# Two reordered attention stages, other banks for one pair of scores, and expert tiles issued one at a time

## Chip, cores and metric

The kernel runs on all 8 cores of one Trainium2 chip. Each core works on 2 of the 16 images and nothing passes between the cores. The metric is the device time of the slowest core in microseconds: the median of 3 runs is 144.34 us (144.22 to 144.40).

## What is computed

The reference, cut to its steps (x is 16 images of 96 channels, 16 by 16 pixels):

```python
x = row_lstm_conv(x)                  # 16 rows, one after the other, with skip projection
x = x + mix(group_norm(x))            # two 16x16 products of reflections
t = tokens(x)                         # 256 tokens of 96 values for each image
t = t + attention_1(layer_norm(t))    # 6 heads of 16, causal
t = t + experts_1(layer_norm(t))      # 4 experts, the best 2 by gate, 96 -> 384 -> 96, GELU
t = t + attention_2(layer_norm(t))
t = t + experts_2(layer_norm(t))
return image(t)
```

An expert layer computes all 4 experts for all tokens, 4 x 384 hidden values in 12 tiles of 128, and adds each expert's output with its gate (zero for those not chosen). The kernel holds nearly all matrix products to float32 accuracy by splitting operands into a high and a low part and adding three products.

## The kernel before

Everything is written out by hand, one instruction stream for each engine with semaphores between them, so the order in which a stream's calls stand is the order in which they are issued, and an instruction that waits holds all behind it on its engine. The two images of a core are the batches `b` 0 and 1 (b0, b1), the two attention and expert layers `l` 0 and 1 (l0, l1). While one batch does its experts, the other finishes its attention.

The eight banks of PSUM are split: `own_bank(b, k)` is bank 4b + k. Tokens and gates use k = 0, projected queries and keys 1 to 3, scores pairwise 0 and 1, 2 and 3, 0 and 1, values 2, shift and heads 3, hidden tiles 1 and 2 (`HIDDEN`), expert outputs 3 and 0 (`Y`).

An attention, for one batch:
- `project_qk` (L699 to L703) gives queries and keys of one of three pairs of heads; ScalarE rounds them (`round_qk`, L442), VectorE forms the low parts (`split_qk`, L1189).
- `scores` (L737 to L746) gives scores that serve for the maximum alone; VectorE takes it (`reduce_scores`, L1196) and `make_shift` (L1203, L1204) lays it out. `transpose_shift` (L755) and ScalarE's `copy_shift` (L453) bring it to where it can be subtracted.
- `shifted_scores` (L776 to L792) computes the scores again, transposed: products (L776, L778, L785) and at the end the subtraction of the maximum (L792). ScalarE takes the exponential (`exp`, L457).
- `project_v` (L720 to L722) and `copy_v` (L448) give values; `weighted_values` (L801, twice, three heads each) multiplies them; `copy_pv` (L462), `transpose_pv` (L811), `normalise_heads` (L1209, L1213), `transpose_heads` (L817), `copy_heads` (L467), `project_heads` (L823) and `add_attention` (L1220) finish.

Then the layer norm (`norm_stats`, `rstd` on GpSimd at L336, `norm_apply` L1173), `transpose_tokens` (L687), `round_here` or `round_tokens` (high part, on VectorE L1179 or ScalarE L433) and `split_tokens` (low part, L1184) lead to the experts. `start_experts` issues hidden tile 0 (`expert_hidden`, L848, L849, L852, the last one on the low part), the gate's product (L832, L834) and hidden tile 1. After that hidden tiles come two at a time into the two halves of one bank, followed by two outputs (`expert_out`, L867, with a bias product L863 ahead of each expert's first). ScalarE's `gelu` (L474) waits for both tiles of a pair. The gates are a chain of 17 short VectorE steps (L1241 to L1265) with one power on GpSimd (L342). `add_expert` (L1281) adds an expert's output to the tokens.

`keep_warm` (L544) issues products of zeros that nobody reads. VectorE also prepares low parts of weights (`low_part`, L1031 to L1035) and the split bias of the experts (`round_b2` L1054, `split_b2` L1059) between its other steps.

Of the kernel before, what the change touches and what calls it, by code (L numbers as in the profile page):

```python
# [15 lines left out]
B = BATCH // NCORES  # L16
T = H * W
# [55 lines left out]
def build(nc, x_d, lstm_d, const_d, vecs_d, att_d, ffn_d, out_d):  # L73
    ctx = ExitStack()
    with ctx:
# [106 lines left out]
        act_h = sb("act_h", [128, B, 4, T])  # L182
# [85 lines left out]
        def shifted_bank(b, j, a):  # L268
            return own_bank(0, HIDDEN[a]) if b and j == NJ - 1 else own_bank(b, SCORES[j][a])
# [4 lines left out]

        def hidden_out(b, i):
            at, half = (i, 0) if i < 2 else ((i // 2 - 1) % 2, i % 2)
            return own_bank(b, HIDDEN[at])[:, half * T:(half + 1) * T]

# [79 lines left out]
        def _(act):  # L358
# [110 lines left out]
            def gelu(l, b, i):  # L469
                e = NI * l + i  # L470
                act.wait_ge(h_mm[b], e + 1 if i < 2 else NI * l + i // 2 * 2 + 2)
                if e >= 4:
                    act.wait_ge(y_mm[b], e - 3)
                nc.scalar.activation(act_h[:, b, i % 4, :], hidden_out(b, i), ACT.Gelu,  # L474
                                     bias=part(ffn_w[l], FFN_AT, "b1")[:, i:i + 1]).then_inc(gelu_done[b], 1)
# [5 lines left out]
            for l in range(LAYERS):  # L481
# [18 lines left out]
                for h in range(NH):  # L500
                    exp(l, 1, h)
                load_table(2 * l + 2, ACT.Gelu)
                act.wait_ge(ffn_loaded[l], 16)
                for i in range(NI):
                    gelu(l, 0, i)
                    if i == 0:
                        copy_pv(l, 1)
# [12 lines left out]
                if l + 1 < LAYERS:  # L520
                    load_table(2 * l + 3, ACT.Exp)
                    copy_v(l + 1, 0)
                    copy_shift(l + 1, 0)
                    for h in range(NH):
                        exp(l + 1, 0, h)
                        if h == 3:
                            round_tokens(2 * l + 2, 1)
# [10 lines left out]
        def _(pe):  # L538
# [219 lines left out]
            def shifted_scores(l, b, j):  # L758

                pe.wait_ge(s_max[b], NJ * (l + 1))  # L760
# [4 lines left out]
                if j == 2 and b:  # L765
                    pe.wait_ge(exp_done[0], NH * (l + 1))
                    pe.wait_ge(pv_copied[0], l + 1)
# [12 lines left out]
                for half_block in range(2):  # L780
                    for a in range(2):
# [5 lines left out]
                           skip_group_check=True)  # L787
                if j == 0:
                    pe.wait_ge(shiftT_copied[b], l + 1)
                for a in range(2):  # L790
# [47 lines left out]
            def expert_hidden(l, b, i):  # L838
                e = NI * l + i
                cols = slice(b * T, (b + 1) * T)  # L840
                pair = i // 2
                if pair:
                    pe.wait_ge(gelu_done[b], NI * l + max(2 * pair - 2, pair))
# [3 lines left out]
                out = hidden_out(b, i)  # L847
# [6 lines left out]
            def expert_out(l, b, i):  # L854
# [11 lines left out]
                for t in range(TB):  # L866
                    last = mm(out[:, t, :], act_h[:, b, i % 4, t * HALF:(t + 1) * HALF],  # L867
# [19 lines left out]
            for l in range(LAYERS):  # L887
                if l == 0:
# [10 lines left out]
                    shifted_scores(l, 0, 2)  # L899
                    weighted_values(l, 0, 0)  # L900
                    scores(l, 1, 1)
                    weighted_values(l, 0, 1)
                    scores(l, 1, 2)
                    transpose_pv(l, 0)
                    project_v(l, 1)
                    transpose_shift(l, 1)
                    transpose_heads(l, 0)
                    shifted_scores(l, 1, 0)
# [3 lines left out]
                else:  # L912
                    for j in range(NJ):
                        project_qk(l, 1, j)
                    weighted_values(l, 0, 0)
                    scores(l, 1, 0)
                    weighted_values(l, 0, 1)
                    scores(l, 1, 1)
                    transpose_pv(l, 0)
                    scores(l, 1, 2)  # L920
                    project_v(l, 1)
                    transpose_heads(l, 0)
                    keep_warm(HIDDEN[0], 1)
                    transpose_shift(l, 1)
                    project_heads(l, 0)
                    shifted_scores(l, 1, 0)
# [3 lines left out]
                keep_warm(TOK, (4, 1)[l])  # L930
# [7 lines left out]
                weighted_values(l, 1, 1)  # L938
                for i in range(NI):
                    if i == 1:  # L940
# [7 lines left out]
                    if i % 2 == 0 and i + 2 < NI:  # L948
                        expert_hidden(l, 0, i + 2)
                        expert_hidden(l, 0, i + 3)  # L950
# [4 lines left out]
                for i in range(NI):  # L955
                    if l + 1 < LAYERS:
# [5 lines left out]
                        if i in (8, 9, 10):  # L962
                            scores(l + 1, 0, i - 8)
                        if i == 11:
                            project_v(l + 1, 0)
                    if i % 2 == 0 and i + 2 < NI:
                        expert_hidden(l, 1, i + 2)
                        expert_hidden(l, 1, i + 3)
                    expert_out(l, 1, i)
                if l + 1 < LAYERS:  # L970
                    transpose_shift(l + 1, 0)
                    shifted_scores(l + 1, 0, 0)
                    shifted_scores(l + 1, 0, 1)
                    keep_warm(NBANKS + HIDDEN[1], 2)
                    transpose_tokens(2 * l + 2, 1)
                    shifted_scores(l + 1, 0, 2)
# [9 lines left out]
        def _(dve):  # L986
# [69 lines left out]
            def split_b2(l):  # L1056

                dve.wait_ge(b2_rounded, LAYERS)
# [244 lines left out]
            for l in range(LAYERS):  # L1303
                first = 2 * l
                differences, shares, ranks, weights = zip(*(gate_steps(l, b) for b in range(B)))
                if l == 0:
# [5 lines left out]
                    low_part(0, 1, 3)  # L1312
                    reduce_scores(l, 1, 0)
                    reduce_scores(l, 1, 1)
                    reduce_scores(l, 1, 2)
                    make_shift(l, 1)
                    normalise_heads(l, 0)
                    low_part(0, 1, 2)
                    round_b2(0)
                    round_b2(1)  # L1320
                    split_b2(0)
                else:
                    split_tokens(first, 1)
                    for j in range(NJ):
# [7 lines left out]
                norm_stats(first + 1, 0)  # L1332
                norm_apply(first + 1, 0)
# [12 lines left out]
                if l == 0:  # L1346
                    split_b2(1)
# [27 lines left out]
                add_expert(l, 1, 2)  # L1375
                if l + 1 < LAYERS:
# [123 lines left out]
```

## Time and profile before

| what | us |
|---|---|
| median of 3 runs | 144.34 |
| the profiled execution | 144.98 |
| span of its slowest core, 7 (the others 141.7 to 142.4) | 143.2 |
| TensorE busy | 134.8 (94%) |
| TensorE loading weights | 111.5 (78%) |
| VectorE busy | 92.4 (65%) |
| ScalarE busy | 80.1 (56%) |
| GpSimd busy | 19.9 (14%) |

Times on the timeline count from the start of core 7's span. TensorE's matmuls are pipelined: the time from one start to the next is what a product takes from the stream, and its length includes the drain. The attention of l0 runs from about 46 to 68 us, the experts of b0 and b1 in l0 to 98 us, the attention of l1 to 116 us, the experts of l1 to 140 us.

### The profile page before, as it was taken

The numbers are of one execution on the slowest core, as the hardware profiler recorded it, in microseconds if no ns is written. First come the engines' busy times: TensorE is split into PE (matmuls) and PEld (weight loads), VectorE is DVE, ScalarE is ACT, GpSimd is POOL, SyncE is SP. The second block draws the span as 40 slices with busy tenths as digits, with TensorE's granted clock in tenths as the row PEclk, the third lists the DMA queues.
The fourth block names the chain that finished last, engine by engine and source line by source line (L and its number), as shares of the span: only waits on it lengthen the run. The fifth ranks groups of instructions, "written<-read, shape, count | busy, mean of one in ns | idle before, by whom it ended". The sixth has DMA issues, their size and how long they took to land.

```text
span 143.2 us, 3641 instructions; the slowest of 8 cores (141.7 to 143.2 us)
## 1 busy us (share of the span) xinstructions
PE 134.8 (94%) x1417; PEld 111.5 (78%) x1417; DVE 92.4 (65%) x364; ACT 80.1 (56%) x224; POOL 19.9 (14%) x40
## 2 busy tenths in 40 slices
PE   6899999999898999999989999999999998999992
PEld 5577767776565888677789899989677768999991
DVE  3157767758798697594368967798277444843811
ACT  4034647777692748458454455783762765455442
POOL 7812000000013000001311050000100113014000
PEclk9999999999999999999999999999999999999999
DMA  3999991000000000000000000000000000000001
GB/s 82 182 293 310 305 368 52 7 0 5 0 0 0 2 5 0 0 5 0 0 0 5 0 0 2 5 0 2 0 5 0 0 5 0 0 0 5 0 0 55
DMA packets 1632, 6.08 MB, mean 42 GB/s; under 512 B 224, under 2 KB 656, under 8 KB 1360
## 3 DMA queue, kind: packets, MB, share of 16 engines
q1 hardware_dynamic: 1344, 5.58, 12.7%
q10 hardware_dynamic: 272, 0.28, 0.7%
q8 instruction: 11, 0.18, 0.6%
q14 instruction: 5, 0.04, 0.1%
HBM read 5.66 MB, written 0.20 MB: 41 GB/s over the span
## 4 chain that ended last, share of the span: by engine, by line
PE 71%; DVE 15%; ACT 5%; DMA 4%; issue 2%; POOL 1%; DVEq 0%
PE psum L867 14%; PE psum L544 9%; PE psum L848 5%; PE psum L579 5%; PE psum L801 4%; PE psum L852 4%; PE psum L849 4%; DMA image<-in_x 4%; DVE blk_max L1196 3%; PE psum L699 2%; ACT neg_high L442 2%; PE psum L776 2%; PE psum L561 2%; PE psum L737 2%; PE psum L700 1%
## 5 line engine op out<-in xcount | busy, mean ns | idle before, releaser
L544 PE MATMUL psum<-idle 128*128 128x512 f32 (+1 forms) x91 | 29.5, 442 | 1.2 <-DVE idle L991 1.2
L474 ACT ACTIVATE act_h<-psum,ffn_w 128x256 f32<-128x256 f32 x48 | 20.9, 471 | 16.9 <-PE psum L852 16.6
L867 PE MATMUL psum<-ffn_w,act_h 128*128 128x96 f32 x192 | 26.6, 272 | 0.0
L867 PEld LDWEIGHTS psum<-ffn_w,act_h 128*128 128x128 f32 x192 | 24.3, 191 | 0.1
L544 PEld LDWEIGHTS psum<-idle 128*128 128x128 f32 x91 | 16.9, 205 | 5.8 <-issue 1.8
L848 PE MATMUL psum<-xh,w_high 128*128 128x256 f32 x48 | 15.8, 329 | 0.3
L852 PE MATMUL psum<-xl,w_high 128*128 128x256 f32 x48 | 13.8, 287 | 0.2 <-DVE xl L1184 0.2
L336 POOL TENSOR_TENSOR ln_rstd<-ln_var,half_neg 128x2 f32<-128x2 f32 x8 | 5.6, 699 | 59.5 <-DVE ln_var L1168 59.2
L849 PE MATMUL psum<-xh,w_low 128*128 128x256 f32 x48 | 13.4, 280 | 0.0
L579 PEld LDWEIGHTS psum<-hid,lstm_w 112*48 112x48 f32 x240 | 9.4, 124 | 4.8 <-DVE hid L1118 4.4
L1196 DVE TENSOR_REDUCE blk_max<-psum 128x6 f32<-128x768 f32 x12 | 11.3, 952 | 2.7 <-PE psum L746 2.7
L442 ACT ACTIVATE neg_high<-psum,const 112x256 fp32r<-112x256 f32 x24 | 9.5, 477 | 4.3 <-PE psum L703 4.2
L457 ACT ACTIVATE probs_T<-psum 128x384 f32<-128x384 f32 x24 | 9.9, 497 | 3.3 <-PE psum L792 3.3
L579 PE MATMUL psum<-hid,lstm_w 112*48 112x32 f32 x240 | 11.2, 211 | 0.7 <-issue 0.3
L1281 DVE SCALAR_TENSOR_TENSOR tok<-psum,gate,tok 128x96 f32<-128x96 f32 x28 | 7.6, 313 | 5.1 <-PE psum L867 4.7
L1189 DVE TENSOR_TENSOR qk_split<-psum,neg_high 112x512 fp32r<-112x512 f32 x12 | 8.1, 689 | 4.0 <-ACT neg_high L442 3.8
L848 PEld LDWEIGHTS psum<-xh,w_high 128*128 128x128 f32 x48 | 9.1, 190 | 1.6 <-issue 1.5
L852 PEld LDWEIGHTS psum<-xl,w_high 128*128 128x128 f32 x48 | 9.0, 188 | 0.6 <-DVE xl L1184 0.4
L849 PEld LDWEIGHTS psum<-xh,w_low 128*128 128x128 f32 x48 | 9.1, 190 | 0.0
L342 POOL TENSOR_TENSOR g_exp<-euler,g_diff 128x8 f32<-128x8 f32 x4 | 6.5, 1636 | 18.4 <-DVE g_diff L1244 18.4
L384 ACT ACTIVATE zero_gf<-psum 112x32 f32<-112x32 f32 x16 | 3.2, 200 | 9.6 <-PE psum L579 5.9
L579 PE MATMUL psum<-hid,ws_mid 112*48 112x32 f32 x120 | 7.9, 209 | 0.0
(182 smaller groups left out, 282.5 us busy)
## 6 DMA issues: line engine op xcount, KB each, us to landing
ffn_w<-in_ffn SPq DMA_DIRECT2D x2, 1544.0 KB, 16.8
att_w<-in_att SPq DMA_DIRECT2D x2, 432.0 KB, 12.3
const<-in_const SPq DMA_DIRECT2D x1, 761.5 KB, 8.1
lstm_w<-in_lstm SPq DMA_DIRECT2D x1, 252.4 KB, 6.0
lstm_w<-in_lstm SPq DMA_DIRECT2D x1, 252.0 KB, 4.4
image<-in_x ACTq DMA_DIRECT2D x1, 192.0 KB, 5.4
out<-out_sb SPq DMA_DIRECT2D x1, 96.0 KB, 1.7
ws_mid<-in_lstm SPq DMA_DIRECT2D x1, 48.0 KB, 5.8
```

What stands on the lines that cost most here:

```text
L442: last = nc.scalar.activation(neg_high[:, b, j, a, :], own_bank(b, QK[j])[0:GM, a * T:(a + 1) * T], ACT.Copy, scale=neg)
L457: nc.scalar.activation(probs_T[:, b, h, :], shifted_bank(b, h // 2, h % 2)[:, 0:3 * HALF], ACT.Exp, scale=QK_SCALE[l]).then_inc(exp_done[b ...
L474: nc.scalar.activation(act_h[:, b, i % 4, :], hidden_out(b, i), ACT.Gelu, bias=part(ffn_w[l], FFN_AT, "b1")[:, i:i + 1]).then_inc(gelu_don ...
L544: mm(bank[at][:, 0:n], idle[:, 0:HALF], idle[:, 0:n], start=True, stop=True)
L579: last = mm(gate_out(r, q)[:, :, 0, :], taps[tap][:, q, :], hid[:, r, :, tap:tap + W], start=False, stop=tap == 2, skip_group_check=True)
L848: mm(out, w1_high[l][:, w], xh[:, cols], start=True, stop=False)
L849: mm(out, w1_low[l][:, w], xh[:, cols], start=False, stop=False)
L852: mm(out, w1_high[l][:, w], xl[:, cols], start=False, stop=True).then_inc(h_mm[b], 1)
L867: last = mm(out[:, t, :], act_h[:, b, i % 4, t * HALF:(t + 1) * HALF], part(ffn_w[l], FFN_AT, "w2")[:, i * C:(i + 1) * C], start=False, st ...
L1189: tt(qk_split[:, b, j, :, :].rearrange("p a t -> p (a t)"), own_bank(b, QK[j])[0:GM, :], neg_high[:, b, j, :, :].rearrange("p a t -> p (a ...
L1196: nc.vector.tensor_reduce(blk_max[:, b, 2 * j:2 * j + 2, :], pair, AX.X, ALU.max).then_inc(s_max[b], 1)
L1281: last = stt((last_tok if final else tok)[:, at, :], out[:, t, :], gate_scalar[:, at, e, :], tok[:, at, :], ALU.mult, ALU.add)
```

## The change

It touches four things.

1. `shifted_scores` is cut in two, `shifted_products` and `subtract_shift`. For b1 the first pair (j = 0) goes into banks 0 and 1, after all exponentials of b0, and its products no longer wait for the maximum; the third pair goes into banks 4 and 5 in place of 1 and 2.
2. TensorE's order in both attentions. In l0 the scores of b1 come one place earlier, the products of its first pair stand ahead of `transpose_heads` of b0, and both weighted values and the transposes of b1 stand ahead of `transpose_tokens`, with `copy_pv` ahead of the table load on ScalarE. In l1 the first weighted values of b0 stand ahead of the projections of b1, and `transpose_shift` of b1 behind `project_heads` of b0. At the end of the experts of l0, `project_v` moves behind `transpose_shift`, scores come earlier, and the second token transposes follow the third shifted pair. Five products of `keep_warm` go.
3. Experts tile by tile: hidden tile, output, hidden tile, output; each tile has a whole bank's first half to itself and waits for the activation two tiles before; three activation buffers in place of four.
4. VectorE's order: each `round_b2` and `split_b2` near its use, `low_part` of four places moved, the tokens of b1 in l1 rounded on VectorE instead of ScalarE, the score reductions of l1 ahead of an expert's sum.

```diff
         def shifted_bank(b, j, a):
-            return own_bank(0, HIDDEN[a]) if b and j == NJ - 1 else own_bank(b, SCORES[j][a])
+            return own_bank(0 if j == 0 else b, SCORES[j][a])
...
-                act.wait_ge(h_mm[b], e + 1 if i < 2 else NI * l + i // 2 * 2 + 2)
-                if e >= 4:
-                    act.wait_ge(y_mm[b], e - 3)
-                nc.scalar.activation(act_h[:, b, i % 4, :], hidden_out(b, i), ACT.Gelu,
+                act.wait_ge(h_mm[b], e + 1)
+                if e >= 3:
+                    act.wait_ge(y_mm[b], e - 2)
+                nc.scalar.activation(act_h[:, b, i % 3, :], own_bank(b, HIDDEN[i % 2])[:, 0:T], ACT.Gelu,
...
                     exp(l, 1, h)
+                if l == 0:
+                    copy_pv(l, 1)
                 load_table(2 * l + 2, ACT.Gelu)
...
-                    if i == 0:
+                    if i == 0 and l:
                         copy_pv(l, 1)
...
+                    copy_shift(l + 1, 0)
                     copy_v(l + 1, 0)
-                    copy_shift(l + 1, 0)
                     for h in range(NH):
                         exp(l + 1, 0, h)
-                        if h == 3:
-                            round_tokens(2 * l + 2, 1)
...
             def shifted_scores(l, b, j):
-
-                pe.wait_ge(s_max[b], NJ * (l + 1))
+                shifted_products(l, b, j)
+                subtract_shift(l, b, j)
+
+            def shifted_products(l, b, j):
+
+                if j == 0 and b:
+                    pe.wait_ge(exp_done[0], NH * (l + 1))
+                else:
+                    pe.wait_ge(s_max[b], NJ * (l + 1))
...
-                if j == 2 and b:
-                    pe.wait_ge(exp_done[0], NH * (l + 1))
-                    pe.wait_ge(pv_copied[0], l + 1)
...
+            def subtract_shift(l, b, j):
                 if j == 0:
                     pe.wait_ge(shiftT_copied[b], l + 1)
+                out = [shifted_bank(b, j, a) for a in range(2)]
...
-                pair = i // 2
-                if pair:
-                    pe.wait_ge(gelu_done[b], NI * l + max(2 * pair - 2, pair))
+                if i >= 2:
+                    pe.wait_ge(gelu_done[b], e - 1)
...
+                    scores(l, 1, 1)
                     weighted_values(l, 0, 0)
-                    scores(l, 1, 1)
+                    scores(l, 1, 2)
                     weighted_values(l, 0, 1)
-                    scores(l, 1, 2)
+                    project_v(l, 1)
                     transpose_pv(l, 0)
-                    project_v(l, 1)
                     transpose_shift(l, 1)
+                    shifted_products(l, 1, 0)
                     transpose_heads(l, 0)
-                    shifted_scores(l, 1, 0)
+                    subtract_shift(l, 1, 0)
                     project_heads(l, 0)
...
-                    weighted_values(l, 0, 0)
+                    weighted_values(l, 0, 1)
                     scores(l, 1, 0)
-                    weighted_values(l, 0, 1)
+                    transpose_pv(l, 0)
                     scores(l, 1, 1)
-                    transpose_pv(l, 0)
                     scores(l, 1, 2)
                     project_v(l, 1)
+                    shifted_products(l, 1, 0)
                     transpose_heads(l, 0)
-                    keep_warm(HIDDEN[0], 1)
+                    project_heads(l, 0)
                     transpose_shift(l, 1)
-                    project_heads(l, 0)
-                    shifted_scores(l, 1, 0)
+                    subtract_shift(l, 1, 0)
...
                 weighted_values(l, 1, 0)
-                keep_warm(TOK, (4, 1)[l])
+                if l == 0:
+                    weighted_values(l, 1, 1)
+                    transpose_pv(l, 1)
+                keep_warm(TOK, (2, 1)[l])
                 transpose_tokens(2 * l + 1, 0)
...
-                weighted_values(l, 1, 1)
+                if l:
+                    weighted_values(l, 1, 1)
                 for i in range(NI):
-                    if i == 1:
+                    if i == 1 and l:
                         transpose_pv(l, 1)
...
-                    if i % 2 == 0 and i + 2 < NI:
+                    if i + 2 < NI:
                         expert_hidden(l, 0, i + 2)
-                        expert_hidden(l, 0, i + 3)
...
-                        if i in (8, 9, 10):
-                            scores(l + 1, 0, i - 8)
-                        if i == 11:
-                            project_v(l + 1, 0)
-                    if i % 2 == 0 and i + 2 < NI:
+                        if i == 8:
+                            scores(l + 1, 0, 0)
+                    if i + 2 < NI:
                         expert_hidden(l, 1, i + 2)
-                        expert_hidden(l, 1, i + 3)
+                    if i in (8, 9) and l + 1 < LAYERS:
+                        scores(l + 1, 0, i - 7)
                     expert_out(l, 1, i)
                 if l + 1 < LAYERS:
                     transpose_shift(l + 1, 0)
+                    project_v(l + 1, 0)
                     shifted_scores(l + 1, 0, 0)
                     shifted_scores(l + 1, 0, 1)
-                    keep_warm(NBANKS + HIDDEN[1], 2)
+                    shifted_scores(l + 1, 0, 2)
                     transpose_tokens(2 * l + 2, 1)
-                    shifted_scores(l + 1, 0, 2)
+                    weighted_values(l + 1, 0, 0)
...
                     low_part(0, 1, 3)
+                    round_b2(0)
                     reduce_scores(l, 1, 0)
                     reduce_scores(l, 1, 1)
+                    low_part(0, 1, 2)
                     reduce_scores(l, 1, 2)
                     make_shift(l, 1)
                     normalise_heads(l, 0)
-                    low_part(0, 1, 2)
-                    round_b2(0)
-                    round_b2(1)
-                    split_b2(0)
                 else:
+                    round_here(first, 1)
                     split_tokens(first, 1)
+                    low_part(1, 1, 3)
...
                 norm_stats(first + 1, 0)
+                if l == 0:
+                    split_b2(0)
                 norm_apply(first + 1, 0)
...
                 if l == 0:
+                    round_b2(1)
                     split_b2(1)
...
                     reduce_scores(l + 1, 0, 0)
-                add_expert(l, 1, 2)
-                if l + 1 < LAYERS:
                     reduce_scores(l + 1, 0, 1)
-                    low_part(1, 1, 3)
                     reduce_scores(l + 1, 0, 2)
                     make_shift(l + 1, 0)
+                add_expert(l, 1, 2)
                 add_expert(l, 1, 3)
```

## Rows read from the trace of the kernel before

**Rows 1.** The page: the chain that ended last, by engine.

```profile
PE 71%; DVE 15%; ACT 5%; DMA 4%; issue 2%; POOL 1%; DVEq 0%
```

**Rows 2.** Stretches: length, busy time of each engine (instructions), granted clock, DMA.

```profile
73.61:82.16 8.55, 8.31 (x74) 8.11 (x72) 7.63 (x32) 4.12 (x10) 0.70 (x1) 1.00 0.01 2
...
139.70:143.20 3.50, 0.89 (x6) 0.35 (x4) 0.54 (x2) 0.88 (x3) 0.00 (x0) 1.00 0.19 56
```

**Rows 3.** Timeline, TensorE, end of l0 attention: start, length, line, tile, count, idle.

```profile
60.58 0.55 PE L811 MATMUL psum<-const,pv_sb 96*128 96x96 f32 x4
...
63.58 0.69 PE L823 MATMUL psum<-att_w,heads_T 97*128 97x96 f32 x4
...
66.45 1.20 PE L544 MATMUL psum<-idle 128*128 128x512 f32 x4
67.49 0.38 PE L687 MATMUL psum<-const,ln_x 128*96 128x128 f32 x2
...
68.48 0.35 PE L848 MATMUL psum<-xh,w_high 128*128 128x256 f32 x1
```

**Rows 4.** Timeline, ScalarE, same stretch.

```profile
59.94 0.59 ACT L462 ACTIVATE pv_sb<-psum 96x512 f32<-96x512 f32 x1 [1.35 <-PE psum L801]
...
62.87 0.38 ACT L467 ACTIVATE heads_T<-psum 96x256 f32<-96x256 f32 x1
...
65.13 1.64 ACT L457 ACTIVATE probs_T<-psum 128x384 f32<-128x384 f32 x4 [0.56 <-PE psum L792]
```

**Rows 5.** Timeline, TensorE, b0's experts in l0 and b1's first tile.

```profile
69.96 0.85 PE L801 MATMUL psum<-probs_T,vals 128*32 128x256 f32 x12
...
73.43 0.42 PE L817 MATMUL psum<-const,heads 128*96 128x128 f32 x2 [0.40 <-DVE heads L1213]
...
82.16 0.38 PE L852 MATMUL psum<-xl,w_high 128*128 128x256 f32 x1 [0.24 <-DVE xl L1184]
```

**Rows 6.** Timeline, VectorE, l0.

```profile
62.87 0.61 DVE L1054 CAST b_high<-ffn_w 2x384 fp32r<-2x384 f32 x2
...
73.29 0.15 DVE L1248 TENSOR_REDUCE g_sum<-g_exp 128x2 f32<-128x8 f32 x1
...
80.56 0.54 DVE L1281 SCALAR_TENSOR_TENSOR tok<-psum,gate,tok 128x96 f32<-128x96 f32 x2
```

**Rows 7.** Timeline, GpSimd, b0's gates in l0.

```profile
70.45 1.64 POOL L342 TENSOR_TENSOR g_exp<-euler,g_diff 128x8 f32<-128x8 f32 x1 [4.07 <-DVE g_diff L1244]
```

**Rows 8.** Timeline, TensorE, experts of l1: one tile with one output, then a pair.

```profile
129.50 0.37 PE L848 MATMUL psum<-xh,w_high 128*128 128x256 f32 x1
...
129.94 0.58 PE L867 MATMUL psum<-ffn_w,act_h 128*128 128x96 f32 x4
130.30 0.36 PE L848 MATMUL psum<-xh,w_high 128*128 128x256 f32 x1
...
133.72 0.36 PE L848 MATMUL psum<-xh,w_high 128*128 128x256 f32 x1
...
134.50 1.03 PE L867 MATMUL psum<-ffn_w,act_h 128*128 128x96 f32 x8
135.31 0.37 PE L848 MATMUL psum<-xh,w_high 128*128 128x256 f32 x1
```

**Rows 9.** Timeline, TensorE, from l0's experts into l1's attention.

```profile
100.41 0.74 PE L544 MATMUL psum<-idle 128*128 128x512 f32 x2
101.42 0.42 PE L687 MATMUL psum<-const,ln_x 128*96 128x128 f32 x2 [0.27 <-DVE ln_x L1173]
...
102.60 0.37 PE L699 MATMUL psum<-xh,qkv_high 128*112 128x256 f32 x1
```

**Rows 10.** Timeline, TensorE, l1 attention: the transposes of b1's shift.

```profile
110.52 0.55 PE L755 MATMUL psum<-const,shift 128*128 128x128 f32 x3 [0.25 <-DVE shift L1204]
```

**Rows 11.** Timeline, ScalarE, l1 attention: the exponentials of b1.

```profile
112.34 2.41 ACT L457 ACTIVATE probs_T<-psum 128x384 f32<-128x384 f32 x6 [0.75 <-PE psum L792]
```

**Rows 12.** Timeline, TensorE, l1: the transposes of b1's heads.

```profile
120.70 0.42 PE L817 MATMUL psum<-const,heads 128*96 128x128 f32 x2 [0.40 <-DVE heads L1213]
```

More of the change, by code:

```diff
@@ L181, in build @@
         ones_r = sb("ones_r", [ROWS, HALF], F32R)
-        act_h = sb("act_h", [128, B, 4, T])
+        act_h = sb("act_h", [128, B, 3, T])
         euler = sb("euler", [128, TILES * NE])
@@ L273, in build @@
         OUT = 1
-        def hidden_out(b, i):
-            at, half = (i, 0) if i < 2 else ((i // 2 - 1) % 2, i % 2)
-            return own_bank(b, HIDDEN[at])[:, half * T:(half + 1) * T]
         OUT_LAST = (1, 2)
@@ L846, in expert_hidden @@
                 w = slice(i * HALF, (i + 1) * HALF)
-                out = hidden_out(b, i)
+                out = own_bank(b, HIDDEN[i % 2])[:, 0:T]
                 mm(out, w1_high[l][:, w], xh[:, cols], start=True, stop=False)
@@ L866, in expert_out @@
                 for t in range(TB):
-                    last = mm(out[:, t, :], act_h[:, b, i % 4, t * HALF:(t + 1) * HALF],
+                    last = mm(out[:, t, :], act_h[:, b, i % 3, t * HALF:(t + 1) * HALF],
                               part(ffn_w[l], FFN_AT, "w2")[:, i * C:(i + 1) * C], start=False, stop=k == NK - 1,
@@ L1056, in split_b2 @@
             def split_b2(l):
-                dve.wait_ge(b2_rounded, LAYERS)
+                dve.wait_ge(b2_rounded, l + 1)
                 stt(b2_split[0:2, l, :, :].rearrange("p e d -> p (e d)"), b2_high[:, l, :].bitcast(F32),
```

## The prediction

> **What bounds the kernel now.** I read the page first. The chain that ended last is mostly TensorE's [rows 1], so a step counts if it moves TensorE's next instruction. Then the table of stretches: between the layer-0 attention and the second batch's experts, VectorE is busy 7.63 of 8.55 us [rows 2], nearly full; elsewhere it has room. Last the timelines of TensorE, ScalarE and VectorE from 59 us on, for the order around each moved line. The kernel has two batches, b0 and b1, and two layers, l0 and l1. In each layer the reader should follow four marks: the transposes of b0's normalised tokens (L687) that open the experts, the first expert product (L848), the low part of b1's first expert tile (L852 at 82.16) and, in l1, the first exponential of b1 (112.34).
>
> **Part 1, l0 attention to the first expert product: 1.48 us later.** Today L687 starts at 67.49 behind one product group of b1 and four fillers. The first expert product follows 0.99 later, at 68.48 [rows 3]. After the change the second group of weighted values (L801) and the transposes of the weighted values (L811) stand ahead of L687, and these need all six exponentials of b1 and ScalarE's copy.
> The early part gains a little. Splitting the first shifted pair into products and subtraction lets the products run before the transposed heads, so the projection of the heads no longer stands behind a whole pair. It is released by the copy of the heads, 62.87 + 0.38 + 0.05 of semaphore time = 63.30, against 63.58 [rows 3, 4]. Everything behind moves 0.28: the last four exponentials, 65.13 to 66.77, end at 66.49 [rows 4].
> From there, in order: 0.06 release, 0.85 for the twelve products L801 [rows 5], 0.06, 0.59 copy [rows 4], 0.05, 0.33 issue time of L811 (of its 0.55 the drain of the last transpose is not waited for) [rows 3], and two fillers at 0.55 (four take 1.04) [rows 3]. Sum 66.49 + 2.49 = 68.98. L687 starts 1.49 later than today; with the same 0.99 the first expert product stands at 69.96, against 68.48. I take 1.48. Bounds: 1.2 if a filler and the copy overlap more, 1.7 if each release costs 0.1. The table load of ScalarE moves behind the copy, ends near 69.5 and is not last: the first activation needs its product, at 70.8.
>
> **Part 2, what the experts' start gets back: 1.5 to 1.9 us of TensorE, under cover.** From the first expert product to the transposes of b1's heads takes 4.95 us today, 68.48 to 73.43 [rows 3, 5]. Three things leave it: the twelve products at 69.96 (0.85 with their drain, 0.78 to the next issue), the transposes L811 (0.33), and the wait for the heads, 0.40 by the row plus some 0.2 of issue [rows 5]. That is 1.5 to 1.9. Alone this would pay for part 1: TensorE would reach b1's first tile 0.0 to 0.4 before today's time.
>
> **Part 3, VectorE becomes last: 0.50 us later at L852.** L852 waits for VectorE's low part of b1's tokens already today, 0.24 by its row [rows 5]. VectorE's chain to it starts with the sum of the gate's powers. Today that is at 73.29 because the heads of b1 are normalised just ahead [rows 6]. After the change the heads are done earlier, and the chain starts when GpSimd has the powers: the power ends 3.61 after the first expert product (70.45 + 1.64 - 68.48) [rows 3, 7], and every step from the one to the other stays; with 0.03 for the release, 69.96 + 3.64 = 73.60, 0.31 later. Behind it the second cast for the experts' bias now stands in this full stretch instead of in the attention: two take 0.61 [rows 6], the split waits for the end of the one, so 0.34. Slack in the chain is only the wait ahead of the expert sum at 80.56, some 0.15 [rows 6]. 0.31 + 0.34 - 0.15 = 0.50: L852 at 82.66. Without its wait TensorE would come to it at 82.16 - 0.24 + 1.48 less the 1.5 to 1.9 of part 2, so at 81.5 to 81.9, and waits about 1 us there: part 2 is lost. Bounds: 0.2 (cast in a gap) to 0.8 (part 1 at its upper end).
>
> **Part 4, the experts tile by tile: 0.** A pair without bias product takes 1.59, 133.72 to 135.31. One tile followed by one output is in the trace too: hidden 129.50 to 129.94 = 0.44, output 129.94 to 130.30 = 0.36, together 0.80, twice 1.60 [rows 8]. The dearer switch from output to hidden occurs twice, but an output behind an output costs as much more. Twenty pairs by 0.01 is 0.2 at most, and the bias products, which now always follow a hidden tile, give about as much back. The extra wait, of hidden tile i+2 on activation i, is on an instruction that was released a hidden tile and two outputs earlier, 1.2 us; behind it on TensorE stands output i, which waits for the same activation, so a late one would be paid once and not twice. Three activation buffers suffice, since output i-3 is issued ahead of hidden tile i.
>
> **Part 5, into l1: -0.07 at its first projection.** The values' projection of b0 moves from before the shift's transposes to behind them, neutral while TensorE is the bound. Ahead of b1's projection at 102.60 come the first weighted values, 0.78; two fillers and a wait for the normalised tokens, 100.41 to 101.42 = 1.01, go [rows 9]. The third shifted pair, now directly behind the second, waits for the second exponential of the pair whose banks it takes; I put 0.16 on that, between 0 and 0.5. Sum 0.78 - 1.01 + 0.16 = -0.07, bounds -0.23 to +0.27.
>
> **Part 6, l1 attention: +0.31.** The weighted values have left, and the reductions run earlier, so the shift is ready near 110.15 instead of before 110.52. But the order is now: products, transposed heads, projection, and only then the shift's transposes. TensorE takes the products (an estimate of 0.5: what part 1's pair has besides its subtraction of some 0.3) ahead of the heads' transposes, then stands for ScalarE's copy (0.38, the length in rows 4) and issues the projection (four products, some 0.45). I get the shift's transposes at 111.0 against 110.52 [rows 10]. Behind them the subtraction alone is left instead of a whole pair, so only about half shows: the first exponential at 112.58 against 112.34 [rows 11], +0.24 with part 5's -0.07 in it, so +0.31 of its own. Bounds -0.2 to +0.6. The first expert product of l1 moves with it.
>
> **Part 7, l1 experts: -0.34.** Here the heads of b1 also hold TensorE, 0.40 by the row [rows 12]. Tile by tile, their source transposes come one hidden tile sooner, 0.33. VectorE has room here, so it stays. Bounds 0 to -0.4.
>
> **Sum.** 0.50 - 0.07 + 0.31 - 0.34 = +0.40. The profiled execution took 144.98, its slowest core 143.2, the rest is outside the program; it stands 0.64 above the median of 144.34. Forecast 145.4 against that execution, and 144.74 against the median: **144.7**, 0.3% slower.
>
> **A rule against it.** Granted clock is 1.00 in every stretch, even in the last, where TensorE is busy 0.89 of 3.50 us [rows 2]; the change takes five fillers out and adds waits of some 0.8 us (for the copy of part 1) and 1 us (part 3). The Trainium skill, "TensorE: Matmul & The Clock Gate", section "HAM oscillation", says that TensorE standing idle long enough between bursts is put back to 1.2 GHz and pays the slow start again. By the row neither wait is longer than one that left the clock up, so the sum holds no clock term; by the rule it would be a rival.
>
> **The rivals.** *Not slower: VectorE does not come last.* If the chain of part 3 ends before TensorE arrives, as it would if the cast and the gate steps fit in gaps, part 2 survives: -0.4 in place of +0.50, with parts 5 to 7 at -0.10 a total of -0.5, 143.9. It decides at 81.5 us: L852 must find its operand there. For it: TensorE rules the chain [rows 1]. Against it: 7.63 of 8.55 busy [rows 2]. Chance 0.19.
> *No difference.* Part 6 is nothing, because the projection finds the heads copied: 0.50 - 0.07 - 0.34 = +0.1, 144.4. For it: the shift is ready sooner. Against it: the copy cannot begin before the transposes that now stand behind the products. Chance 0.25.
> *Switching costs more.* In the pair two hidden tiles take 0.78, 133.72 to 134.50, so the first costs 0.44 and the second 0.34 [rows 8]. If twenty more are dear, with nothing back from the outputs, that is 2.0 more, 146.7. Against it the sum of 0.80 [rows 8]. Chance 0.05.
> *The clock falls* in a wait: no row shows the lower level, so it has no price but lies above my range. Chance 0.04.
>
> **How the numbers follow.** My forecast's own case has 0.47 and spans 144.4 to 145.2. Slower by over 0.2% (0.29 us, about what a measurement of this kernel tells from no change) is 0.47 + 0.05 + 0.04 = 0.56; same 0.25; faster 0.19. The range 143.8 to 145.4 takes in the faster case and the bounds of part 3 and part 6, and leaves out the last two rivals and some of the upper tail.
>
> **What would show it.** L687 near 69.0 and L848 near 70.0; L852 of b1's first tile late, with a wait of about 1 us on VectorE; tile plus output 0.80; the shift's transposes of b1 in l1 behind the projection, and the first exponential there at about +0.7 on today's clock; the heads' wait at 120.70 halved. I am wrong if L852 waits under 0.4, if a tile with its output takes over 0.85, or if the l1 attention gets shorter.

## The result and the profile after

149.91 us median (148.73 to 151.06) against 144.37 for the kernel before on the same chip: ratio 1.035, 95% interval 1.028 to 1.042. The forecast was 144.7, at most 145.4. The profiled execution took 150.07, its slowest core is now core 1. Medians here and below are of all executions, while ratios and their intervals leave out those that count as slow, here the one at 151.06.

The page of the changed kernel: span, the TensorE line and the granted clock in 40 slices, the chain.

```profile
span 148.3 us, 3631 instructions; the slowest of 8 cores (144.6 to 148.3 us)
...
PE   6799999999998999988997999999978999999992
...
PEclk9999999999999999999999999999985557999999
...
PE 67%; DVE 15%; ACT 8%; DMA 3%; issue 3%; POOL 2%; DVEq 0%; ACTq 0%
```

The clock line carries the news: about 110 us (108 to 111, by core), in layer 1's attention, TensorE's granted clock falls to half, 1.2 instead of 2.4 GHz. The chain [rows 1] looks as before, since a slower TensorE is still TensorE. By core (span, mean granted clock) the changed kernel shows it on all eight; these are the two ends:

```profile
core 1: 148.3 us, clock 0.953
...
core 3: 144.6 us, clock 0.976
```

Before, every core had 1.000. Broadly, the longer a core stayed at the lower level, the longer it took.

Stretches of core 1 after (length, busy time of TensorE, weight loads, VectorE, ScalarE and GpSimd with their counts, granted clock, DMA):

```profile
106.00:110.00 4.00, 3.59 (x36) 2.86 (x36) 3.68 (x9) 0.33 (x1) 0.00 (x0) 1.00 0.00 0
110.00:114.00 4.00, 2.95 (x18) 2.53 (x17) 1.39 (x7) 1.27 (x4) 0.69 (x1) 0.54 0.00 0
114.00:118.00 4.00, 4.00 (x30) 2.61 (x29) 0.37 (x2) 3.38 (x7) 0.00 (x0) 0.50 0.00 0
118.00:122.00 4.00, 4.00 (x21) 3.09 (x22) 1.50 (x6) 0.80 (x3) 0.39 (x1) 0.50 0.00 0
```

and the same four of core 7 before, each 0.91 later, since its first projection of layer 0 starts 0.91 later:

```profile
106.91:110.91 4.00, 3.64 (x39) 2.86 (x34) 3.27 (x8) 1.22 (x3) 0.00 (x0) 1.00 0.00 0
110.91:114.91 4.00, 3.92 (x52) 3.10 (x50) 1.76 (x8) 3.04 (x8) 0.70 (x1) 1.00 0.00 0
114.91:118.91 4.00, 3.86 (x34) 2.84 (x32) 1.50 (x6) 2.59 (x5) 1.19 (x1) 1.00 0.01 4
118.91:122.91 4.00, 3.60 (x34) 3.43 (x33) 2.58 (x15) 2.17 (x6) 0.44 (x1) 1.00 0.00 0
```

Core 1's clock fell near 110.2. The 4 us ahead of that, and the same 4 us before:

```profile
106.20:110.20 4.00, 3.41 (x36) 2.66 (x34) 3.48 (x8) 0.47 (x2) 0.00 (x0) 1.00 0.00 0
```

```profile
107.11:111.11 4.00, 3.64 (x37) 3.00 (x35) 3.07 (x8) 1.23 (x4) 0.00 (x0) 1.00 0.00 0
```

Ahead of its fall TensorE is busy 3.41 of 4.00 us where it was busy 3.64. From 114 on it is busy without a break, yet gets through 30 and then 21 instructions in 4 us, where core 7 before got through 34 and 34.

To set the steps beside the prediction, every time is counted from the first projection of layer 0, which starts at 46.56 on core 7 before and at 45.65 on core 1 after. TensorE's timeline of core 7 before (that one row), then of core 1 after:

```profile
46.56 0.36 PE L699 MATMUL psum<-xh,qkv_high 128*112 128x256 f32 x1
```

```profile
45.65 0.36 PE L694 MATMUL psum<-xh,qkv_high 128*112 128x256 f32 x1
...
67.15 0.55 PE L813 MATMUL psum<-const,pv_sb 96*128 96x96 f32 x4 [0.70 <-ACT pv_sb L457]
...
68.03 0.38 PE L682 MATMUL psum<-const,ln_x 128*96 128x128 f32 x2
...
69.02 0.36 PE L849 MATMUL psum<-xh,w_high 128*128 128x256 f32 x1
...
75.27 0.36 PE L849 MATMUL psum<-xh,w_high 128*128 128x256 f32 x1
...
75.70 0.58 PE L868 MATMUL psum<-ffn_w,act_h 128*128 128x96 f32 x4
76.06 0.37 PE L849 MATMUL psum<-xh,w_high 128*128 128x256 f32 x1
...
81.73 0.38 PE L853 MATMUL psum<-xl,w_high 128*128 128x256 f32 x1 [1.12 <-DVE xl L1188]
...
102.11 0.37 PE L694 MATMUL psum<-xh,qkv_high 128*112 128x256 f32 x1
...
108.19 0.31 PE L715 MATMUL psum<-qkv_high,xh 128*128 128x96 f32 x1 [0.41 <-DVE blk_max L1200]
...
109.60 0.42 PE L819 MATMUL psum<-const,heads 128*96 128x128 f32 x2
110.49 1.17 PE L825 MATMUL psum<-att_w,heads_T 97*128 97x96 f32 x4 [0.47 <-ACT heads_T L462]
111.45 0.85 PE L750 MATMUL psum<-const,shift 128*128 128x128 f32 x3
...
115.85 1.50 PE L803 MATMUL psum<-probs_T,vals 128*32 128x256 f32 x12
```

Against [rows 3] the tokens' transposes stand 22.38 after the mark instead of 20.93 (+1.45) and the first expert product 23.37 instead of 21.92 (+1.45). b1's first tile against [rows 5]: 36.08 instead of 35.60 (+0.48), with a wait of 1.12. A tile and its output take 0.43 + 0.36 [rows 8]. Layer 1's projection of b1 [rows 9] is 0.42 later. Up to there the prediction's steps hold. Behind 110 us they don't: the weighted values L803 take 1.50 where the same twelve took 0.85 in [rows 5].

### The profile page after: what moved, and what is told of

Read it like the earlier page. It is cut to its first block, busy times and chain, and to the rows that moved or that the text cites. A ratio compares the mean times of both kernels' runs of the same rounds, so it can differ in the third digit from the quotient of the medians.

```text
span 148.3 us, 3631 instructions; the slowest of 8 cores (144.6 to 148.3 us)
## 1 busy us (share of the span) xinstructions
PE 137.6 (93%) x1412; PEld 114.1 (77%) x1412; DVE 92.7 (63%) x365; ACT 82.0 (55%) x223; POOL 20.2 (14%) x40
## 4 chain that ended last, share of the span: by engine, by line
PE 67%; DVE 15%; ACT 8%; DMA 3%; issue 3%; POOL 2%; DVEq 0%; ACTq 0%
PE psum L868 11%; PE psum L539 9%; PE psum L574 5%; PE psum L849 4%; PE psum L803 4%; PE psum L853 3%; DMA lstm_w<-in_lstm 3%; ACT neg_high L437 3%; PE psum L850 3%; PE psum L794 2%; PE psum L775 2%; PE psum L784 2%; ACT probs_T L452 2%; PE psum L825 2%; PE psum L694 1%
## 5 line engine op out<-in xcount | busy, mean ns | idle before, releaser
L469 ACT ACTIVATE act_h<-psum,ffn_w 128x256 f32<-128x256 f32 x48 | 22.7, 475 | 20.4 <-PE psum L853 18.6
L539 PE MATMUL psum<-idle 128*128 128x512 f32 (+1 forms) x86 | 28.1, 444 | 1.2 <-DVE idle L995 1.2
L868 PE MATMUL psum<-ffn_w,act_h 128*128 128x96 f32 x192 | 27.5, 271 | 0.0
L868 PEld LDWEIGHTS psum<-ffn_w,act_h 128*128 128x128 f32 x192 | 24.9, 191 | 0.1
L539 PEld LDWEIGHTS psum<-idle 128*128 128x128 f32 x86 | 16.2, 208 | 5.4 <-issue 1.6
L849 PE MATMUL psum<-xh,w_high 128*128 128x256 f32 x48 | 17.8, 371 | 0.1
L850 PE MATMUL psum<-xh,w_low 128*128 128x256 f32 x48 | 13.9, 289 | 0.0
L853 PEld LDWEIGHTS psum<-xl,w_high 128*128 128x128 f32 x48 | 9.5, 197 | 1.4 <-DVE xl L1188 1.3
L850 PEld LDWEIGHTS psum<-xh,w_low 128*128 128x128 f32 x48 | 9.6, 200 | 0.0
L803 PE MATMUL psum<-probs_T,vals 128*32 128x256 f32 (+1 forms) x96 | 8.1, 381 | 0.3 <-ACT probs_T L452 0.3
```

Of the source, the lines that this page charges most:

```text
L469: nc.scalar.activation(act_h[:, b, i % 3, :], own_bank(b, HIDDEN[i % 2])[:, 0:T], ACT.Gelu, bias=part(ffn_w[l], FFN_AT, "b1")[:, i:i + 1]) ...
L539: mm(bank[at][:, 0:n], idle[:, 0:HALF], idle[:, 0:n], start=True, stop=True)
L803: last = mm(own_bank(b, PV)[VD * j:VD * (j + 1), g * T + k * HALF:(g + 1) * T], vals[:, TB * b + k, h, :], probs_T[:, b, h, k * T:T + k * ...
L849: mm(out, w1_high[l][:, w], xh[:, cols], start=True, stop=False)
L850: mm(out, w1_low[l][:, w], xh[:, cols], start=False, stop=False)
L853: mm(out, w1_high[l][:, w], xl[:, cols], start=False, stop=True).then_inc(h_mm[b], 1)
```

## Experiments

The theory: at TensorE's full clock the change costs what the steps sum to, and the rest is the clock. The rival: the new order itself costs the five microseconds, and the clock is a companion. All ratios are to the kernel before on the same chip.

**Fillers late.** The changed kernel:

```diff
 transpose_heads(l, 0)
+keep_warm(PV, 2)
 project_heads(l, 0)
 transpose_shift(l, 1)
+keep_warm(PV, 2)
 subtract_shift(l, 1, 0)
```

> The changed kernel with two fillers (bank 2 of b0, free by then) in each of the two places in l1's attention where TensorE stands for ScalarE: after the transposes of b0's heads and after the transposes of b1's shift. They fill waits of 0.47 and 0.58 us and so cost at most 0.2 us. Theory A (the whole excess over the forecast is TensorE at the lower clock level, brought about by thinner work in l1's attention): granted clock 1.00 on all cores until the end, 144.7 (144.2 to 145.2). Theory B (the order itself is several us longer, the clock only goes with it): 148 or more.

Measured: 149.22 us, ratio 1.028 (1.018 to 1.037). The clock still fell on seven cores, between 108.3 and 109.5, ahead of the added products, but came back sooner. Core 1 kept it and took 143.0. That core shows the change without the clock; its added products end in the waits for ScalarE, as the heads' projection starts 0.06 after ScalarE's copy ends at 110.30 (TensorE and, last, ScalarE's exponentials of b1):

```profile
45.51 0.36 PE L694 MATMUL psum<-xh,qkv_high 128*112 128x256 f32 x1
...
101.97 0.37 PE L694 MATMUL psum<-xh,qkv_high 128*112 128x256 f32 x1
...
108.06 0.31 PE L715 MATMUL psum<-qkv_high,xh 128*128 128x96 f32 x1 [0.41 <-DVE blk_max L1202]
...
108.86 0.39 PE L775 MATMUL psum<-qk_split 48*128 48x256 f32 x2
...
109.47 0.42 PE L819 MATMUL psum<-const,heads 128*96 128x128 f32 x2
...
110.88 0.49 PE L750 MATMUL psum<-const,shift 128*128 128x128 f32 x3
...
112.43 2.40 ACT L452 ACTIVATE probs_T<-psum 128x384 f32<-128x384 f32 x6 [0.53 <-PE psum L794]
```

From the mark to the end of the core: 143.0 - 45.51 = 97.49, before 143.2 - 46.56 = 96.64, after 148.3 - 45.65 = 102.65. So order costs 0.85 and the clock 5.16 on the slowest core.

**One filler, and another order.** The changed kernel with `keep_warm(PV, 1)` behind `transpose_heads(l, 0)`, about what the kernel before has there; then, without it:

```diff
 transpose_heads(l, 0)
-project_heads(l, 0)
 transpose_shift(l, 1)
+project_heads(l, 0)
 subtract_shift(l, 1, 0)
```

> The changed kernel with the one filler that it took out of l1's attention put back behind the transposes of b0's heads (bank 2 in place of 1, which now holds scores). If the taken filler is the cause of the lower clock: 1.00 and 144.7. If what counts is the order and the two waits for ScalarE, one filler in the first wait is not enough: clock about 0.96 and 148 to 150.

> The changed kernel with the transposes of b1's shift ahead of the projection of b0's heads in l1, as in the kernel before; no filler. TensorE then issues the transposes while ScalarE copies the heads. By my sum the first exponential of b1 comes some 0.4 us sooner. If the two waits one behind the other bring the clock down: 1.00 and 144.4. If it is the taken filler and the weighted values that left: the clock falls all the same, 147.5 to 149.5.

Measured: 150.84 us, 1.040 (1.027 to 1.053), and 148.47, 1.029 (1.018 to 1.039). In the profiled executions the clock fell on all cores of both. With the one filler two cores also fell near 83 us, at the wait of part 3. Putting either back is not enough, so neither the filler that was dropped nor the place of the projection is the cause by itself.

**The kernel before without its filler.**

```diff
-keep_warm(HIDDEN[0], 1)
 transpose_shift(l, 1)
```

> The kernel before without the one filler in l1's attention, nothing else changed. The transposes of b1's shift wait for VectorE there, so no time is won: 144.3 to 144.4 with the clock at 1.00, if the new order is needed for the clock to fall. If the filler alone keeps the clock: about 0.97 and 147 or more.

Measured: ten executions, four from 144.32 to 144.53, the others from 145.92 to 150.03. In five of these, at 148.22 to 150.03, one to four cores were at 0.951 to 0.977 and the rest at 0.996 or more. With the filler, no core was below 0.996 in the 13 executions of the kernel before on that chip. Where the clock stayed up, nothing changed: ratio 1.000 (0.995 to 1.005). No trace was kept of an execution whose clock fell, so that it fell in this stretch is argued, not shown. By these counts one product of some 0.2 us decides: the kernel before stands at the edge. The profiled execution kept the clock on all eight cores with TensorE as thin as ahead of the fall above; core 1:

```profile
106.00:110.00 4.00, 3.41 (x40) 2.54 (x34) 3.65 (x9) 1.22 (x3) 0.00 (x0) 1.00 0.00 0
```

**The parts alone.** The kernel before with only the tiles one by one (own bank each, three activation slots), with only layer 0's attention, and with both:

```diff
-out = hidden_out(b, i)
+out = own_bank(b, HIDDEN[i % 2])[:, 0:T]
...
-expert_hidden(l, 0, i + 3)
```

> The kernel before with one part of the change alone: the experts' tiles one by one, each in its own bank, with three slots for the activated values; both attentions are left as they were. By my prediction's parts 4 and 7 a tile with its output takes 0.80 us as before, and the heads' wait in layer 1 halves: 144.2 us (144.0 to 144.6), granted clock 1.00 on every core. Rival: the short tiles leave gaps in the experts that lower TensorE's clock there or cost 0.05 us in each of the 48 tiles: 146 us or more.

> The kernel before with layer 0's attention of the change alone (the order of TensorE there, the first shifted pair of the second half in the first half's banks, the second half's values transposed ahead of the experts, the bias rows rounded earlier); experts in pairs and layer 1's order as before. By parts 1 to 3 of my prediction the wait of the second half's first tile for the low part of its tokens appears and costs 0.5 us: 144.9 us (144.6 to 145.2), granted clock 1.00 in layer 1's attention. Rival: TensorE's clock falls at that wait, near 83 us, on some cores as it did on two cores of the run with one filler: 146 to 148 us. If layer 0's part is the cause of the whole loss: 149 us.

> The kernel before with two parts of the change together, the experts tile by tile and layer 0's attention; the way into layer 1 and layer 1's attention as before. If the parts add up (tiles alone -0.9 us of the median, layer 0 alone +0.5 of the shortest runs): 144.1 us (143.8 to 144.6), clock 1.00, so that all of the rest of the loss belongs to layer 1's attention and the way into it. If VectorE's chain in layer 0 eats the gain of the tiles: 144.9 us.

Measured: tiles 143.58 us, 0.994 (0.989 to 0.999), below the kernel before; layer 0 145.65, 1.006 (1.002 to 1.009); both 146.06, 1.005 (1.001 to 1.010), shortest 144.42. In layer 1's attention the clock stayed at 1.00 in the profiled execution of all three. The tiles gain 0.94, where parts 4 and 7 make 0.34. VectorE and then TensorE, core 7 of the tiles alone, whose mark is at 45.86:

```profile
72.19 0.15 DVE L1245 TENSOR_REDUCE g_sum<-g_exp 128x2 f32<-128x8 f32 x1
```

```profile
80.86 0.39 PE L851 MATMUL psum<-xl,w_high 128*128 128x256 f32 x1
```

VectorE's gate sum is at 26.33 instead of 26.73 [rows 6] and b1's first tile at 35.00 instead of 35.60 [rows 5]: b1's heads, normalised just ahead of the gate, come sooner. From its mark to its end the core takes 141.6 - 45.86 = 95.74, against 96.64 before. With layer 0's attention that gain is gone (b1's first tile at 36.05 on core 5 of both, whose mark is at 46.09); I put that down to the heads, which have then left that stretch. And the wait of part 3 is no longer safe. Core 5 of both together, TensorE, then its stretches on both sides of the wait:

```profile
82.14 0.39 PE L860 MATMUL psum<-xl,w_high 128*128 128x256 f32 x1 [1.10 <-DVE xl L1195]
```

```profile
78.00:82.90 4.90, 3.80 (x34) 3.60 (x33) 3.83 (x11) 2.13 (x5) 0.19 (x1) 1.00 0.00 0
82.90:86.30 3.40, 3.40 (x17) 3.40 (x17) 2.31 (x14) 1.08 (x3) 1.89 (x2) 0.50 0.00 0
```

Cores 2 and 5 fell so, and took 143.8 and 144.5 where the others took 142.0 to 142.6. Core 0 waited the same 1.10 and kept the clock. One to three cores were at 0.988, the mean of these two, in seven of the ten executions of both together and one core in four of the ten of layer 0 alone; this lifts their medians.

**The weighted values, and the order, put back.** The changed kernel with the first weighted values of layer 1 back in the attention; then, instead, with the order behind them undone:

```diff
 project_qk(l, 1, j)
+weighted_values(l, 0, 0)
 weighted_values(l, 0, 1)
...
-weighted_values(l + 1, 0, 0)
```

```diff
 scores(l, 1, 0)
+scores(l, 1, 1)
 transpose_pv(l, 0)
-scores(l, 1, 1)
...
-shifted_products(l, 1, 0)
 transpose_heads(l, 0)
-project_heads(l, 0)
+keep_warm(PV, 1)
 transpose_shift(l, 1)
-subtract_shift(l, 1, 0)
+project_heads(l, 0)
+shifted_scores(l, 1, 0)
```

> The changed kernel with layer 1's first weighted values of the first half (12 products, 0.78 us) back behind the projections of the second half, where the kernel before has them, and no filler. If their leaving is what thinned that stretch: the clock stays at 1.00 there on most cores, 145.2 us (144.5 to 146.0). If the filler that was dropped, or the rest of the order, decides: the clock falls at 108 to 111 us as in the changed kernel, 148 to 150 us.

> The changed kernel with layer 1's attention put back into the order of the kernel before (the products of the first shifted pair back with its subtraction, the shift transposed ahead of the heads' projection, one filler behind the heads' transposes); the first weighted values stay ahead of the second half's projections. If the new order behind the heads is what lowers TensorE's clock: 1.00 there, and by sums of the runs so far some 144.5 us (144.0 to 145.0). If the weighted values that left that stretch are enough to lower it, or the stretch is at the margin with one filler: single cores fall, 147 to 150 us.

Measured: 150.46 us, 1.043 (1.036 to 1.049), all cores low, so the values' leaving is not the cause alone. The second took 149.25, without an interval; half of the cores fell. Core 1 fell twice, near 83 and near 110; core 3 kept the clock:

```profile
core 1: 147.4 us, clock 0.954
...
core 3: 142.2 us, clock 1.000
```

Putting either part back is not enough: this stretch lost its cover, the work that keeps TensorE busy, in several places at once.

**Fillers early.** The changed kernel, seven fillers; then only the first three:

```diff
 scores(l, 1, 0)
+keep_warm(HIDDEN[0], 1)
 transpose_pv(l, 0)
 scores(l, 1, 1)
 scores(l, 1, 2)
+keep_warm(HIDDEN[0], 2)
 project_v(l, 1)
 shifted_products(l, 1, 0)
 transpose_heads(l, 0)
+keep_warm(PV, 2)
 project_heads(l, 0)
 transpose_shift(l, 1)
+keep_warm(PV, 2)
 subtract_shift(l, 1, 0)
```

> The changed kernel with seven filler products in layer 1's attention, set ahead of the point where the clock fell too: one before the first weighted values are transposed, two before the second half's values are projected (TensorE idle 0.41 us there), two before the heads are projected (idle 0.47), two before the shift is subtracted (idle 0.58). A filler takes 0.21 us, so nearly all of them lie in waits. If the clock is the whole cause: granted clock 1.00 from 100 to 131 us on every core, 144.9 us (144.4 to 145.6). If the clock fell because of something that fillers don't mend, or half of the loss is the order itself: 147 us or more.

> The changed kernel with only the first three of the seven fillers: one before the first weighted values are transposed, two before the second half's values are projected, none behind. All three end ahead of the point where the clock fell in the changed kernel. If the stretch ahead of 109 us is what the clock answered to: 1.00 on nearly every core, 145.3 us (144.8 to 145.8). If the waits behind the heads' transposes count as well: the clock falls on some cores, later than in the changed kernel (112 us or later), 147 to 149 us.

Measured, seven: 145.43 us, 1.010 (1.006 to 1.014). No useful work was added or moved, and the excess over the kernel before falls from 5.54 to 0.91 us. In the profiled execution the clock stayed up on all cores; in four others, at 146.50 to 147.03, one to three cores were at 0.986 to 0.988, as in the fall at the wait of part 3, but no trace shows where. Core 1 in the stretches that stand above:

```profile
106.00:110.00 4.00, 4.00 (x40) 3.23 (x38) 3.38 (x8) 0.50 (x2) 0.00 (x0) 1.00 0.00 0
110.00:114.00 4.00, 3.81 (x39) 2.76 (x40) 1.76 (x8) 2.37 (x7) 0.70 (x1) 1.00 0.00 0
```

Three: 149.16, 1.025 (1.017 to 1.033). No core fell before 111.9; three kept the clock, five fell at 111.9 to 112.8, in the second wait behind the heads or up to 0.5 us after it. So both groups of waits count, and the rival theory falls: at full clock the change costs 0.9 us, the clock the rest. Core 1 and core 6 with three fillers, behind the same waits of 0.47 and 0.58, TensorE and then the stretch of each:

```profile
112.18 0.69 PE L794 MATMUL psum<-shift_T,neg_sel 64*128 64x384 f32 x2 [0.58 <-ACT shift_T L448]
```

```profile
111.00:114.00 3.00, 2.42 (x20) 2.18 (x20) 1.76 (x8) 1.36 (x3) 0.69 (x1) 0.70 0.00 0
```

```profile
111.67 0.44 PE L794 MATMUL psum<-shift_T,neg_sel 64*128 64x384 f32 x2 [0.58 <-ACT shift_T L448]
```

```profile
111.00:114.00 3.00, 2.34 (x32) 1.80 (x34) 1.56 (x8) 2.34 (x6) 0.70 (x1) 1.00 0.00 0
```

**A version that beats both.** The kernel before with the tiles one by one and the way into layer 1 of the change, layer 0's attention and the order behind the heads as before, and fillers where TensorE stands:

```diff
+weighted_values(l + 1, 0, 0)
...
 scores(l, 1, 0)
+keep_warm(HIDDEN[0], 2)
 scores(l, 1, 1)
...
 transpose_heads(l, 0)
-keep_warm(HIDDEN[0], 1)
+keep_warm(HIDDEN[0], 2)
```

> A version to beat both kernels: the kernel before with the tiles one by one and the way into layer 1 of the change (scores and weighted values of the first half early), layer 0's attention and the order behind the heads in layer 1 as before, and with fillers where TensorE stands: one ahead of the third shifted pair, two behind the second half's first scores, two instead of one behind the heads' transposes. If the early weighted values bring the shift 0.3 us sooner as on the full-clock cores with layer 1's order undone, and the fillers hold the clock: 143.3 us (143.0 to 143.8), clock 1.00. If the stretch is too thin in spite of them: single cores fall at 108 to 112 us, 146 to 149 us.

Measured: 143.63 us, 0.993 (0.989 to 0.997), 0.9 below the kernel before. Its difference to the tiles alone (143.58, measured at another time) can't be told.

## Why the prediction was wrong

The step that failed is "A rule against it": "By the row neither wait is longer than one that left the clock up, so the sum holds no clock term." The row [rows 2] was the last stretch of a core whose trace ends with it, so an answer of the clock could not show any more. Nor is it true that "no row shows the lower level": other cores of that same trace show it in their last stretch, as core 3 before (same columns):

```profile
138.00:140.00 2.00, 1.08 (x7) 0.54 (x6) 0.54 (x2) 0.88 (x3) 0.00 (x0) 1.00 0.06 19
140.00:141.00 1.00, 0.00 (x0) 0.00 (x0) 0.00 (x0) 0.00 (x0) 0.00 (x0) 1.00 0.55 159
141.00:143.20 2.20, 0.00 (x0) 0.00 (x0) 0.00 (x0) 0.00 (x0) 0.00 (x0) 0.64 0.00 0
```

What the runs showed in its place is a clock term of 5.16 us on the slowest core: the clock fell to half at 108 to 111 us on all eight cores.

I also looked for one long wait, and named those of parts 1 and 3. They came as argued, 0.70 and 1.12 us, and in the profiled execution all eight cores kept the clock through both. The fall came elsewhere, in a stretch whose longest waits were 0.41 and 0.47 us. That the wait of part 3 is not safe either shows on two cores of both parts together, with 1.10 us. The Trainium skill ("TensorE: Matmul & The Clock Gate", section "HAM oscillation — how this bites in real kernels") says that a wait between bursts of products can put TensorE back to its lower clock; the traces agree on the direction, but in layer 1's attention no single long gap was needed (0.47 us at most). Of the rivals, "The clock falls in a wait" came nearest, at a chance of 0.04; it had the clock right, but the waits were short ones and not the two that were named.

The steps of the sum, from the mark, at full clock (core 1 with late fillers, against core 7 before):

| step | predicted | measured |
|---|---|---|
| 1 first expert product | +1.48 | +1.45 |
| 2, 3 b1's first tile | +0.50 | +0.48 |
| 4 tile and output | 0.80 us | 0.79 us |
| 5 projection in l1 | -0.07 | 0.42 - 0.48 = -0.06 |
| 6 first exponential in l1 | +0.31 | 1.14 - 0.42 = +0.72 |
| 7 to the end | -0.34 | 0.85 - 1.14 = -0.29 |
| sum | +0.40 | +0.85 |

Rows 1 to 4 are from core 1 after, which had the clock up to there. (Row 6: 112.43 - 45.51 = 66.92 against 112.34 - 46.56 = 65.78.) Part 6 is the one mis-sized term: the shift's transposes came 1.41 later than before, where my 0.50 and 0.48 make 0.98. I wrote "the reductions run earlier, so the shift is ready near 110.15". They don't: on core 1 after the first starts 60.46 after the mark instead of 60.05, and the shift is copied at 63.99 instead of 63.66. VectorE after, core 1:

```profile
106.11 2.03 DVE L1200 TENSOR_REDUCE blk_max<-psum 128x6 f32<-128x768 f32 x2
...
109.64 0.17 DVE L1207 COPY shift<-blk_max 128x6 f32<-128x6 f32 x1
```

The first two reductions follow each other without a gap, so VectorE sets the pace, and of the 0.78 us of TensorE that left the stretch most turned into waiting, 0.41 of it ahead of L715: from the projection to L715 it is 108.06 - 101.97 = 6.09 instead of 6.31. The same move thus gave little time and took cover from the clock. The products ahead of the heads then took 0.61 (108.86 to 109.47), not 0.5.

Parts 2, 3, 5 and 7 went as argued. In part 7 the heads' transposes start 0.63 after the output ahead of them (119.81 to 120.44, core 1 with late fillers) instead of 1.01 (119.69 to 120.70). That the tiles alone gain 0.9 does not contradict part 4: in the change VectorE's chain is last there, as part 3 has it. The sum 0.85 + 5.16 less the 0.91 by which core 1's mark comes earlier is 5.10; the two profiled executions differ by 150.07 - 144.98 = 5.09.

What stays open: which of the removed covers weighs most, since every single one that was put back left cores at the lower clock.

## What to carry to other kernels

Before taking fillers or work off TensorE, read its busy time in each stretch at full clock, the same work before and after the planned move, and price a fall: here some 5 us on the slowest core. A granted clock of 1.00 in the last stretch of a trace proves nothing, and a row counts as a bound only if the trace runs on long enough to show the answer. Where another engine sets the pace, moving TensorE's work away gives little time and takes cover.

## What was unexpected of the hardware

The clock fell on all eight cores, on core 1 with TensorE busy 3.41 of the last 4.00 us and no wait over 0.47, yet eight cores of the kernel before without its filler, busy 3.40 to 3.46 from 106 to 110, kept it in the profiled execution. One filler of some 0.2 us went with the step from 144.4 to 148 to 150 in five of ten executions. The same program splits by core: core 1 and core 6 with three fillers had the same waits, 0.47 and 0.58 us, and were at 0.70 and 1.00 over the next stretch. At the lower level the twelve weighted values took 1.50 instead of 0.85. The slowest of eight cores sets the time, so a fall on some of them is enough: with layer 1's order undone three or four cores were low in each of four executions, and none took less than 148.29.
